# Atrous attention on one core: two PSUM banks for the weighted values, the output transpose moved behind the transposed scores, and the projection with its input in two half-precision parts

## The chip, the cores and the metric

One core of one Trainium2 chip runs the whole kernel. The metric is the device time of one launch in microseconds (us), as the median of several runs.

## What is computed

The input x is 4 images of 256 channels, 64 x 64 pixels. The reference, cut to what matters here:

```python
qh = q.reshape(B, num_heads, hd, H, W)                    # 8 heads of 32 channels
kp = _unfold3(k, r).reshape(B, num_heads, hd, 9, H, W)    # 3 x 3 neighbours at distance r
attn = jax.nn.softmax(jnp.einsum('bnchw,bnckhw->bnkhw', qh, kp) * scale, axis=2)
vp = _unfold3(v, r).reshape(B, num_heads, hd, 9, H, W)
out = jnp.einsum('bnkhw,bnckhw->bnchw', attn, vp)
...
t1 = tx + _window_attn(n1, qkv1_w, proj1_w, proj1_b, NUM_HEADS, 1)   # likewise r = 2, r = 3
cat = concatenate([xc1, t1, t2, t3, pool]); tr = relu(bn(conv1x1(cat, tc_trans_w)))
tr = tr + mlp(ln(tr))                                      # 1x1, depthwise 3x3, 1x1
return x + ...
```

A group norm stands ahead of it. The projection of each attention and its share of tc_trans are folded into one 256 x 256 matrix per dilation, comp_w.

## The kernel before

Every image goes through the same stages, in a loop over 4 images: group norm and `front` (layer norm and the parts that need no attention), `attention`, `layer_norm2`, and the MLP in strips of 8 rows. The change touches the attention alone, and the set-up of its weights.

**Attention.** The three dilations (r = 1, 2, 3) are cut into 25 strips: 8 of r = 1, 8 of r = 2, each with 8 blocks, and 9 of r = 3, each with 9 blocks. A block is 8 x 8 queries of one lattice of pixels and the 10 x 10 keys around them. That is 209 blocks for one image, 836 in all. Each engine walks the same iterations n = 0, 1, ..., each with its own stage of several blocks, and semaphores tie the stages together:

- TensorE (PE), iteration n: `scores(n)` (4 matmuls into bank n % 2), `turn_max(n-1)` (transposes the row maxima), the projections of the strip before if this block has them, `weigh(n-4)` (12 matmuls, weights times values, into bank 6), `turn_out(n-5)` (transposes the normalised output, fp32, into bank 7), `scores_t(n-2)` (8 matmuls, the scores with keys on partitions, into bank 4 or 5), and then at most one task of `make`.
- ScalarE (ACT), iteration n: `high_part` of the task made in iteration n-1, `copy_max(n-1)`, `copy_out(n-5)` (bank 7 into the strip buffer attn, fp32), `exps(n-2)` (two exponentials, one stored in fp16, one in fp32).
- VectorE (DVE), iteration n: `take_max(n)`, `low_part` of the task of iteration n-1, `add` of the projections, `normalise(n-4)` (a reciprocal and two multiplications out of bank 6 into an).
- GpSimd (POOL), iteration n: `low_weights(n)` (fp32 exponential minus its fp16 part) and `gather(n+5)` (two copies of the keys).
- SyncE (SP) issues the transfers: `queries_apart` (4 for the first, 12 for the second query task of a strip), `values_out` (2 for each value task) and `values_in(n+4)` (1 for each block, which waits for an older `weigh`).

**Tasks.** `make_tasks` plans 196 tasks for one image: k (key), v (value), q (query) and p (projection). A k, v or q task is 6 fp16 matmuls of 512 columns (12 of 256 for v), into bank 2 or 3 in turn. Its input and weights are in two fp16 parts, a high one and a low one, and three of the four products of the parts are taken. A p task is 2 fp32 matmuls of 512 columns. FIRST_CHUNKS says how many chunks of keys and values of r = 1 are made ahead of the first block, in `BEFORE`; MADE_AHEAD how many blocks ahead of its first reader a task has to be made; PROJECT_AT the block of a strip in which both p tasks of the strip before are done. A block with projections takes no other task. With the plan as it is, the blocks of two neighbouring strips of r = 1 carry `q q k v k P v k` and `q q v k v P k v`, where P is both projections; blocks 122, 123 and 124 all carry a v, and blocks of the last six strips carry nothing besides q and P.

A task is free for the bank two tasks later when `low_part` (or `add`) has read it. The two buffers vstage of a v task are free again when the transfers of the v task two before have landed.

The waits around the change, as `weigh` and `turn_out` have them:

```python
pe.wait_ge(norm_done, nth(b, n))      # weigh(n): normalise(n-1) has read bank 6
pe.wait_ge(norm_done, nth(b, n + 1))  # turn_out(n): normalise(n) is done
pe.wait_ge(at_copied, nth(b, n))      # turn_out(n): copy_out(n-1) has read bank 7
```

Of the kernel before, what the change touches and what calls it, by code (L numbers as in the profile page):

```python
# [113 lines left out]
FIRST_CHUNKS = 3  # L114

MADE_AHEAD = 6

NOT_BEFORE = 33
PROJECT_AT = 5


def make_tasks():

    before = [Task("q", 1, 0, 0), Task("q", 1, 0, 1)]
    by_block, taken = {}, set()
    for st in STRIPS:
        if st.index + 1 < len(STRIPS):
            for t in range(CT):  # L130
                by_block[st.first + t] = [Task("q", STRIPS[st.index + 1].r, st.index + 1, t)]
        taken |= {st.first, st.first + 1} | ({st.first + PROJECT_AT} if st.index else set())
# [24 lines left out]
    return before, by_block  # L157
# [6 lines left out]
PROJECT_BY_BLOCK = {st.first + PROJECT_AT: st.index - 1 for st in STRIPS[1:]}  # L164
for _n in range(NB):
    if _n in PROJECT_BY_BLOCK:
        ALL += [Task("p", STRIPS[PROJECT_BY_BLOCK[_n]].r, PROJECT_BY_BLOCK[_n], t) for t in range(CT)]
        BY_BLOCK.setdefault(_n, [])
    ALL += BY_BLOCK.get(_n, [])
# [57 lines left out]
def build(nc, x, wqkv, wproj, wtrans, wconv, wpool, wc1, wc2, wdw, vecs, hvecs, consts, out):  # L227
    with ExitStack() as ctx:
# [11 lines left out]
        comp_w = sb("comp_w", [P, 3, 2, C])  # L240
# [25 lines left out]
        work = sb("work", [P, NV * VROW + 2 * 2 * VROW + 2 * 512 + 2 * 512 + 2 * PAIRS * HD + 2 * CHUNK + 2 * NKB * PAIRS * NK // 2 + CT * NBMAX * NQ])  # L266
# [12 lines left out]
        pb = [work[0:NK, o + i * 512:o + (i + 1) * 512] for i in range(2)]  # L279
        o += 2 * 512  # L280
        ph = [work[0:NK, o + i * 512:o + (i + 1) * 512].bitcast(F16).rearrange("p (s n) -> p s n", s=2) for i in range(2)]
        o += 2 * 512
        an = work[:, o:o + 2 * PAIRS * HD].rearrange("p (i j c) -> p i j c", i=2, j=PAIRS)
        o += 2 * PAIRS * HD
        attn = work[:, o:o + 2 * CHUNK].rearrange("p (a r w) -> p a r w", a=2, r=CH_ROWS)
        o += 2 * CHUNK
# [31 lines left out]


# [72 lines left out]
        qd_zero, weights_low = sem("qd_zero"), sem("weights_low")  # L392
# [40 lines left out]
        def query_views(task, bank_, dst):  # L433
# [12 lines left out]
            return out  # L446

# [134 lines left out]
        def _(pool):  # L582
# [79 lines left out]
            def low_weights(b, n):  # L662

                pool.wait_ge(exp_done, nth(b, n + 1))
                pool.wait_ge(pv_ready, nth(b, max(n - 1, 0)))
                pool.sem_inc(pool_passed, 1)
                nc.gpsimd.tensor_tensor(ph[n % 2][:, 1], pb[n % 2], ph[n % 2][:, 0], ALU.subtract).then_inc(weights_low, 1)  # L667
# [60 lines left out]
        def _(pe):  # L728
# [147 lines left out]
            def weigh(b, n):  # L876
# [3 lines left out]
                pe.wait_ge(norm_done, nth(b, n))  # L880
                for j in range(PAIRS):
                    for m, (s0, s1) in enumerate([(0, 0), (0, 1), (1, 0)]):
                        last = mm(bank[6][:, j * 65:(j + 1) * 65], ph[n % 2][:, s0, j * P:(j + 1) * P], vb[n % NV][:, s1, j, :],  # L883
                                  start=(m == 0), stop=(m == 2))
                last.then_inc(pv_ready, 1)

            def turn_out(b, n):
                pe.wait_ge(norm_done, nth(b, n + 1))
                pe.wait_ge(at_copied, nth(b, n))
                nc.tensor.transpose(bank[7][:, 0:P], an[:, n % 2].rearrange("p j c -> p (j c)"), ident).then_inc(at_ready, 1)  # L890

            def make(b, task):
# [26 lines left out]
            def attention(b):  # L919
# [4 lines left out]
                for n in range(NB + 5):  # L924
# [132 lines left out]
        def _(dve):  # L1057
            for q in (stats, g_ready, pool_done, tb3_done, rs_done, n_done, n1_high, n1_done, acc_init, *freed, max_done,
# [52 lines left out]
            for i in range(3):  # L1111
                v.tensor_copy(comp_w[:, i].rearrange("p e c -> p (e c)"), bank[i][:, :])
# [119 lines left out]
            def normalise(b, n):  # L1232
                o_ = bank[6][:, 0:PAIRS * 65].rearrange("p (j c) -> p j c", j=PAIRS)
# [8 lines left out]
                last.then_inc(norm_done, 1)  # L1242

# [27 lines left out]
            def attention(b):  # L1271
# [7 lines left out]
                for n in range(NB + 5):  # L1279
# [105 lines left out]
        def _(act):  # L1385
# [64 lines left out]
            def exps(b, n):  # L1450
                act.wait_ge(st_ready, nth(b, n + 1))
                act.wait_ge(pv_ready, nth(b, max(n - 1, 0)))
                fn(ph[n % 2][:, 0], bank[4 + n % 2][0:NK, :], ACT.Exp, scale=HD ** -0.5)  # L1453
                fn(pb[n % 2], bank[4 + n % 2][0:NK, :], ACT.Exp, scale=HD ** -0.5).then_inc(exp_done, 1)  # L1454
# [9 lines left out]
            def copy_out(b, blk):  # L1464
# [3 lines left out]
                if blk.turn == 0 and st_.index:  # L1468
                    for t in range(CT):
                        task = FIND["p", 0, st_.index - 1, t]  # L1470
                        act.wait_ge(made[task.index % 2], bank_count(b, task))
                a = blk.col + blk.skip * st_.r
                fn(attn[:, :, :, a:blk.col + (QB - 1) * st_.r + 1:st_.r],  # L1473
                   bank[7][:, 0:P].rearrange("p (e y x) -> p e y x", e=2, y=QB)[:, :, :, blk.skip:], ACT.Copy).then_inc(at_copied, 1)
# [24 lines left out]
            def attention(b):  # L1499
# [7 lines left out]
                for n in range(NB + 5):  # L1507
# [4 lines left out]
                    if 0 <= n - 5 < NB:  # L1512
                        copy_out(b, BLOCKS[n - 5])
# [83 lines left out]
SETUP_LINKS = 17  # L1597
# [70 lines left out]
```

## Time and profile before

| | |
|---|---|
| median of 3 runs | 5024.95 us (5024.91 to 5030.35) |
| the profiled execution, its own time | 5029.95 us |
| its span in the profile | 5028.1 us |
| granted TensorE clock, mean | 0.93 |
| busy share PE / DVE / ACT / POOL | 81% / 73% / 62% / 58% |
| chain of waits, by engine | PE 47%, DVE 15%, issue 15%, ACT 14% |

The busy shares are averages over stages with different limits. The first block of the first image starts at 262 us, the next stage at about 894 us, so the attention takes some 630 us of each image, four times over, about half of the span. The other half is untouched. A line such as L883 is the line of kernel.py that issues the instruction. The columns of the tables are named ahead of the rows below.

### The profile page before, as it was taken

To read this page: it belongs to the slowest core of one execution; us is meant where nothing else is said; L and a number is where in the kernel's file an instruction comes from. 1 tells how busy PE (TensorE), PEld (TensorE's weight loads), DVE (VectorE), ACT (ScalarE), POOL (GpSimd) and SP (SyncE) were. 2 spreads that over 40 slices of the span, in tenths; PEclk is the share of its full clock that TensorE was granted. 3 is DMA by queue.
4 is the path that set the end of the run, shared out by engine and by line. 5 is a ranking of instruction groups with operands and counts; after the bars stand their busy time and mean duration, and the time that the engine had idled before them with its cause. 6 is when DMAs were issued, how large, how long until landed. Compare 5 with 4: busy or idle time off the path is not lost.

```text
span 5028.1 us, 114078 instructions
## 1 busy us (share of the span) xinstructions
PE 4084.9 (81%) x35576; PEld 2460.1 (49%) x35576; DVE 3654.9 (73%) x7343; ACT 3097.6 (62%) x5980; POOL 2912.2 (58%) x3717
## 2 busy tenths in 40 slices
PE   2889888699488988779958998877985799886897
PEld 2366666344236665534424666653332466664343
DVE  4667766599677776569967776757996677665898
ACT  0478778455258877745535887864543588786454
POOL 1356668366336666746633666765662466685565
PEclk6999999899799999989979999999997999999998
DMA  4044433000114433300012443320001244332000
GB/s 157 13 91 94 92 84 78 36 25 25 57 26 96 91 90 85 86 22 25 25 48 46 92 92 92 82 79 12 25 25 48 60 93 92 89 82 66 21 25 22
DMA packets 474256, 313.22 MB, mean 62 GB/s; under 512 B 264932, under 2 KB 453344, under 8 KB 470240
## 3 DMA queue, kind: packets, MB, share of 16 engines
q1 hardware_dynamic: 473696, 306.31, 24.2%
q8 instruction: 283, 4.64, 0.4%
q14 instruction: 277, 2.27, 0.1%
HBM read 148.18 MB, written 74.60 MB: 44 GB/s over the span
## 4 chain that ended last, share of the span: by engine, by line
PE 47%; DVE 15%; issue 15%; ACT 14%; POOL 4%; SPq 2%; DMA 2%; DVEq 0%; ACTq 0%; POOLq 0%
PE bank L1013 7%; PE bank L1026 6%; PE bank L900 6%; PE bank L997 5%; PE bank L915 5%; DVE bank L1350 4%; PE bank L883 3%; ACT keys L1491 3%; DVE keys L1252 2%; ACT work L1454 2%; ACT work L1453 2%; POOL work L667 2%; ACT room L1460 2%; PE bank L830 2%; PE bank L811 2%
## 5 line engine op out<-in xcount | busy, mean ns | idle before, releaser
L667 POOL TENSOR_TENSOR work<-work 100x512 f16<-100x512 f32 x836 | 965.5, 1155 | 766.9 <-ACT work L1454 422.7
L1350 DVE SCALAR_TENSOR_TENSOR bank<-keys,dw_w,bank 128x512 f32<-128x512 f32 (+2 forms) x1696 | 1176.5, 704 | 99.5 <-PE bank L1013 45.7
L1230 DVE TENSOR_REDUCE mx<-bank 128x4 bf16<-128x400 f32 x836 | 479.9, 574 | 302.6 <-PE bank L856 287.9
L915 PE MATMUL bank<-n,qkv_w 128*128 128x512 f16 x2352 | 585.7, 387 | 71.7 <-DVE n L1217 40.1
L883 PE MATMUL bank<-work 100*128 100x65 f16 x10032 | 447.9, 194 | 227.2 <-DVE work L1240 157.4
L1013 PE MATMUL bank<-keys,room 128*128 128x512 f16 (+1 forms) x2304 | 544.0, 382 | 12.7 <-POOL keys L606 12.4
L883 PEld LDWEIGHTS bank<-work 100*128 100x128 f16 x10032 | 381.6, 97 | 343.5 <-issue 275.8
L1026 PE MATMUL bank<-room,keys 128*128 128x512 f16 (+2 forms) x1728 | 417.2, 383 | 158.7 <-POOL room L613 152.3
L1453 ACT ACTIVATE work<-bank 100x512 f16<-100x512 f32 x836 | 495.3, 593 | 28.2 <-PE bank L873 20.1
L1240 DVE TENSOR_TENSOR work<-bank,rec 64x128 f32<-64x128 f32 x1672 | 482.9, 289 | 40.4
L1460 ACT ACTIVATE room<-bank 4x512 f16<-4x512 bf16 x836 | 492.5, 589 | 20.2
L655 POOL COPY work<-keys 128x400 f16<-128x400 f16 x836 | 442.4, 529 | 97.6 <-DVE keys L1252 97.6
L1454 ACT ACTIVATE work<-bank 100x512 f32<-100x512 f32 x836 | 497.0, 595 | 0.0
L1577 ACT ACTIVATE room<-bank,hvec 128x512 f16<-128x512 f32 (+2 forms) x288 | 184.2, 639 | 493.8 <-DVE bank L1350 491.9
L1473 ACT ACTIVATE work<-bank 128x128 f32<-128x128 f32 (+2 forms) x836 | 248.1, 297 | 356.0 <-PE bank L890 330.4
L613 POOL TENSOR_TENSOR room<-room 128x512 f16<-128x512 f32 (+2 forms) x288 | 302.5, 1051 | 269.3 <-ACT room L1578 268.9
L658 POOL COPY work<-keys 64x400 f16<-64x400 f16 x836 | 442.6, 529 | 0.0
L900 PE MATMUL bank<-work,comp_w 128*128 128x512 f32 x800 | 393.6, 625 | 58.3 <-DVE work L1256 33.5
L997 PE MATMUL bank<-n,work 128*128 (+1 forms) x1536 | 402.1, 402 | 20.8 <-DVE n L1307 20.8
L1013 PEld LDWEIGHTS bank<-keys,room 128*128 128x128 f16 x2304 | 226.8, 99 | 292.0 <-POOL keys L606 18.0
L1252 DVE TENSOR_TENSOR keys<-bank,keys 64x512 f16<-64x512 f32 x384 | 265.7, 692 | 127.5 <-ACT keys L1491 123.2
L915 PEld LDWEIGHTS bank<-n,qkv_w 128*128 128x128 f16 x2352 | 216.7, 100 | 277.5 <-issue 60.6
(161 smaller groups left out, 7827.4 us busy)
## 6 DMA issues: line engine op xcount, KB each, us to landing
work<-vimg SPq DMA_DIRECT2D x836, 101.6 KB
vimg<-work SPq DMA_DIRECT2D x384, 130.0 KB, 2.6
room<-work SPq DMA_DIRECT2D x512, 64.0 KB, 2.0
room<-work SPq DMA_DIRECT2D x288, 72.0 KB, 2.1
g<-x_dram SPq DMA_DIRECT2D x8, 2048.0 KB, 10.0
room<-work SPq DMA_DIRECT2D x512, 32.0 KB, 2.0
room<-x_dram SPq DMA_DIRECT2D x56, 256.0 KB, 3.0
out_dram<-room SPq DMA_DIRECT2D x56, 256.0 KB, 2.1
```

The lines of the kernel that those rows point to most:

```text
L667: nc.gpsimd.tensor_tensor(ph[n % 2][:, 1], pb[n % 2], ph[n % 2][:, 0], ALU.subtract).then_inc(weights_low, 1)
L883: last = mm(bank[6][:, j * 65:(j + 1) * 65], ph[n % 2][:, s0, j * P:(j + 1) * P], vb[n % NV][:, s1, j, :], start=(m == 0), stop=(m == 2))
L900: last = mm(to[:, :], comp_w[:, task.r - 1, hp, task.part * P:(task.part + 1) * P], attn[:, hp].rearrange("p r w -> p (r w)"), start=(hp = ...
L915: last = mm(to[:, :], qkv_w[:, s0, task.r - 1, k, col:col + P], n1[:, s1, k, y:y + (QB - 1) * r + 1:r, :], start=(m == 0), stop=(m == 5))
L997: last = mm(bank[3 + m % 2][:, :], c1_w[:, s0, k, j * P:(j + 1) * P], n1[:, s1, k, bass.ds(s * CH_ROWS + m // HT * CH_ROWS, CH_ROWS), :], ...
L1013: last = mm(tap_bank[j][:, k0 * W:k1 * W], diag[:, j, k, s0, :], hb16[j % 2][:, s1, k0:k1, k:k + W], start=(i + k == 0), stop=(i == 2 and ...
L1026: last = mm(bank[5 + t][:, k0 * W:k1 * W], c2_w[:, s0, j, t * P:(t + 1) * P], h2h[m % 2][:, s1, k0 * W:k1 * W], start=(j == 0 and i == 0), ...
L1240: last = v.tensor_tensor(an[q, n % 2], o_[q, :, HD * hp:HD * hp + HD], rec[q, n % 2, :].unsqueeze(2).to_broadcast([NQ, PAIRS, HD]), ALU.mult)
L1350: last = v.scalar_tensor_tensor(sums, win, dw_w[:, m, k:k + 1], sums, ALU.mult, ALU.add)
L1453: fn(ph[n % 2][:, 0], bank[4 + n % 2][0:NK, :], ACT.Exp, scale=HD ** -0.5)
L1454: fn(pb[n % 2], bank[4 + n % 2][0:NK, :], ACT.Exp, scale=HD ** -0.5).then_inc(exp_done, 1)
L1460: fn(qe[blk.strip.index % 2][MAXROW:MAXROW + PAIRS, :, blk.turn, :], bank[n % 2][MAXROW:MAXROW + PAIRS, 448:448 + P // 2].bitcast(BF16).un ...
```

## The change

- `weigh` writes bank 6 or bank 7 in turn (pv_out), and `turn_out` writes columns 320 to 447 of the same bank (turned). `weigh(n)` waits for at_low of block n-2, no longer for norm_done of block n-1; `turn_out` no longer waits for at_copied.
- On PE the order in an iteration becomes `scores(n)`, `turn_max(n-1)`, one projection if the block has one, `scores_t(n-2)`, `turn_out(n-6)`, `weigh(n-5)`, task. `weigh` and `turn_out` work one block later than before, and there is one iteration more at the end (NB + 6).
- The buffers of the weights, pb and ph, are three each instead of two, and the waits of `exps` and `low_weights` on `weigh` reach one block further back.
- attn is two buffers (strips in turn), each with a high and a low fp16 part. `copy_out` writes the high part. A new DVE instruction for each block, `low_out(n-6)`, subtracts it from the PSUM columns and stores the low part; it stands ahead of `normalise(n-5)` on DVE.
- comp_w is split into two fp16 parts in the set-up (3 subtractions more), and a p task is 6 fp16 matmuls of 512 columns.
- The two p tasks of a strip go to two neighbouring blocks (PROJECT_AT 5 becomes 6, and 7), one each; `add` likewise. FIRST_CHUNKS 3 becomes 4, MADE_AHEAD 6 becomes 5. Worked through `make_tasks`, every strip of r = 1 from the second, and every strip of r = 2, then carries `q q k v k v P P`; no block between two tasks is free there; 18 tasks stand in `BEFORE` instead of 14; and 33 blocks of r = 3 carry no task, where before 47 did.
- The scratch for dynamic transfers is set to 2048.

```diff
-FIRST_CHUNKS = 3
-MADE_AHEAD = 6
+FIRST_CHUNKS = 4
+MADE_AHEAD = 5
-PROJECT_AT = 5
+PROJECT_AT = 6
...
-PROJECT_BY_BLOCK = {st.first + PROJECT_AT: st.index - 1 for st in STRIPS[1:]}
+PROJECT_BY_BLOCK = {st.first + PROJECT_AT + t: (st.index - 1, t) for st in STRIPS[1:] for t in range(CT)}
...
+        pv_out = [bank[6 + i][:, 0:PAIRS * 65] for i in range(2)]
+        turned = [bank[6 + i][:, 320:320 + P] for i in range(2)]
...
             def low_weights(b, n):
-                pool.wait_ge(pv_ready, nth(b, max(n - 1, 0)))
+                pool.wait_ge(pv_ready, nth(b, max(n - 2, 0)))
...
             weigh:
-                pe.wait_ge(norm_done, nth(b, n))
+                pe.wait_ge(at_low, nth(b, max(n - 1, 0)))
...
             turn_out:
                 pe.wait_ge(norm_done, nth(b, n + 1))
-                pe.wait_ge(at_copied, nth(b, n))
...
             make, a p task:
-                    pe.wait_ge(at_copied, nth(b, STRIPS[task.at].blocks[-1].index + 1))
-                    for hp in range(2):
-                        last = mm(to[:, :], comp_w[:, task.r - 1, hp, task.part * P:(task.part + 1) * P],
-                                  attn[:, hp].rearrange("p r w -> p (r w)"), start=(hp == 0), stop=(hp == 1))
+                    pe.wait_ge(at_low, nth(b, STRIPS[task.at].blocks[-1].index + 1))
+                    for m, (s0, s1, hp) in enumerate(terms):
+                        last = mm(to[:, :], comp_w[:, s0, task.r - 1, hp, task.part * P:(task.part + 1) * P],
+                                  attn[task.at % 2][:, s1, hp].rearrange("p r w -> p (r w)"), start=(m == 0), stop=(m == 5))
...
             PE, one iteration:
-                        for t in range(CT):
-                            make(b, FIND["p", 0, PROJECT_BY_BLOCK[n], t])
-                    if 0 <= n - 4 < NB:
-                        weigh(b, n - 4)
-                    if 0 <= n - 5 < NB:
-                        turn_out(b, n - 5)
+                        make(b, FIND["p", 0, *PROJECT_BY_BLOCK[n]])
                     if 0 <= n - 2 < NB:
                         scores_t(b, BLOCKS[n - 2])
+                    if 0 <= n - 6 < NB:
+                        turn_out(b, n - 6)
+                    if 0 <= n - 5 < NB:
+                        weigh(b, n - 5)
...
+            def low_out(b, blk):
+                dve.wait_ge(at_copied, nth(b, blk.index + 1))
+                v.tensor_tensor(in_strip(blk, 1), turned_out(blk), in_strip(blk, 0), ALU.subtract).then_inc(at_low, 1)
...
             DVE, one iteration:
-                        for t in range(CT):
-                            add(b, FIND["p", 0, PROJECT_BY_BLOCK[n], t])
-                    if 0 <= n - 4 < NB:
-                        normalise(b, n - 4)
+                        add(b, FIND["p", 0, *PROJECT_BY_BLOCK[n]])
+                    if 0 <= n - 6 < NB:
+                        low_out(b, BLOCKS[n - 6])
+                    if 0 <= n - 5 < NB:
+                        normalise(b, n - 5)
...
             exps:
-                act.wait_ge(pv_ready, nth(b, max(n - 1, 0)))
+                act.wait_ge(pv_ready, nth(b, max(n - 2, 0)))
...
             copy_out:
-                fn(attn[:, :, :, a:blk.col + (QB - 1) * st_.r + 1:st_.r],
-                   bank[7][:, 0:P].rearrange("p (e y x) -> p e y x", e=2, y=QB)[:, :, :, blk.skip:], ACT.Copy).then_inc(at_copied, 1)
+                fn(in_strip(blk, 0), turned_out(blk), ACT.Copy).then_inc(at_copied, 1)
```

## Rows read from the trace of the kernel before

**Rows 1.** The page, costliest groups, `copy_out`: xcount, busy us, mean ns, idle before.
```profile
L1473 ACT ACTIVATE work<-bank 128x128 f32<-128x128 f32 (+2 forms) x836 | 248.1, 297 | 356.0 <-PE bank L890 330.4
```
**Rows 2.** Windows, attention of image one: busy (count) per engine, clock, DMA share, GB/s.
```profile
262.00:894.00 632.00, 545.42 (x6681) 396.57 (x6679) 431.47 (x1158) 497.22 (x1066) 432.95 (x620) 0.98 0.38 86
```
**Rows 3.** Timeline of PE, scores of blocks 24, 40, 173, 182: start, us, line.
```profile
337.72 0.35 PE L856 MATMUL bank<-work,room 96*128 96x100 f16 x4
...
388.10 0.35 PE L856 MATMUL bank<-work,room 96*128 96x100 f16 x4
...
790.91 0.35 PE L856 MATMUL bank<-work,room 96*128 96x100 f16 x4
...
813.18 0.34 PE L856 MATMUL bank<-work,room 96*128 96x100 f16 x4
```
**Rows 4.** Timeline of PE, a block without a wait, then one behind a key task.
```profile
385.59 0.35 PE L856 MATMUL bank<-work,room 96*128 96x100 f16 x4
...
389.41 0.53 PE L883 MATMUL bank<-work 100*128 100x65 f16 x12 [0.91 <-DVE work L1240]
...
390.37 1.46 PE L915 MATMUL bank<-n,qkv_w 128*128 128x512 f16 x6
391.66 0.34 PE L856 MATMUL bank<-work,room 96*128 96x100 f16 x4
```
**Rows 5.** Timeline of ACT and DVE in the same stretch.
```profile
385.79 1.21 ACT L1491 ACTIVATE keys<-bank 64x512 f16<-64x512 f32 x2
...
387.03 1.40 DVE L1252 TENSOR_TENSOR keys<-bank,keys 64x512 f16<-64x512 f32 x2 [0.48 <-ACT keys L1491]
388.46 0.18 DVE L1235 RECIPROCAL rec<-bank 128x4 f32<-128x4 f32 x1
...
389.30 0.57 DVE L1230 TENSOR_REDUCE mx<-bank 128x4 bf16<-128x400 f32 x1
```
**Rows 6.** Timeline of PE, projections of r = 1, the block behind, and projections of r = 3.
```profile
402.96 1.93 PE L900 MATMUL bank<-work,comp_w 128*128 128x512 f32 x4
...
409.19 0.53 PE L883 MATMUL bank<-work 100*128 100x65 f16 x12 [0.39 <-DVE work L1240]
...
868.55 3.67 PE L900 MATMUL bank<-work,comp_w 128*128 128x512 f32 x8
```
**Rows 7.** Timeline, the longest stall of the attention: three value tasks in a row.
```profile
659.11 0.60 ACT L1485 ACTIVATE work<-bank 128x512 f16<-128x512 f32 x1 [7.92 <-DMA vimg<-work]
...
660.55 3.78 PE L900 MATMUL bank<-work,comp_w 128*128 128x512 f32 x4 [7.45 <-DVE work L1256]
```
**Rows 8.** Groups by line and shape, DVE, attention: xcount, busy us, mean ns, idle.
```profile
L1260 DVE TENSOR_TENSOR work<-bank,work 128x192 f16<-128x192 f32 x54 | 15.9, 350 | 3.6 <-ACT work L1496 3.5
L1260 DVE TENSOR_TENSOR work<-bank,work 128x256 f16<-128x256 f32 x32 | 12.1, 419 | 1.0
```
**Rows 9.** Timeline of ACT, blocks of r = 3 without a task.
```profile
708.65 0.59 ACT L1460 ACTIVATE room<-bank 4x512 f16<-4x512 bf16 x1
...
710.51 0.59 ACT L1460 ACTIVATE room<-bank 4x512 f16<-4x512 bf16 x1
```
**Rows 10.** Timeline of SP's queue: the transfers' issue for one strip.
```profile
296.67 2.58 SPq L515 DMA_DIRECT2D room<-work  x4
...
299.29 5.09 SPq L521 DMA_DIRECT2D room<-work  x8
304.50 1.65 SPq L534 DMA_DIRECT2D work<-vimg  x2
306.27 1.34 SPq L500 DMA_DIRECT2D vimg<-work  x2
```
**Rows 11.** Timeline of PE, tasks ahead of the first block: two neighbouring key tasks.
```profile
242.71 1.47 PE L915 MATMUL bank<-n,qkv_w 128*128 128x512 f16 x6 [1.40 <-DVE keys L1252]
...
246.91 1.47 PE L915 MATMUL bank<-n,qkv_w 128*128 128x512 f16 x6 [1.42 <-DVE keys L1252]
```

More of the change, by code:

```diff
@@ L131, in make_tasks @@
                 by_block[st.first + t] = [Task("q", STRIPS[st.index + 1].r, st.index + 1, t)]
-        taken |= {st.first, st.first + 1} | ({st.first + PROJECT_AT} if st.index else set())
+        taken |= {st.first, st.first + 1} | ({st.first + PROJECT_AT + t for t in range(CT)} if st.index else set())
     waiting = []
@@ L163 @@
 BEFORE_N = len(BEFORE)
-PROJECT_BY_BLOCK = {st.first + PROJECT_AT: st.index - 1 for st in STRIPS[1:]}
+PROJECT_BY_BLOCK = {st.first + PROJECT_AT + t: (st.index - 1, t) for st in STRIPS[1:] for t in range(CT)}
 for _n in range(NB):
     if _n in PROJECT_BY_BLOCK:
-        ALL += [Task("p", STRIPS[PROJECT_BY_BLOCK[_n]].r, PROJECT_BY_BLOCK[_n], t) for t in range(CT)]
+        ALL.append(Task("p", STRIPS[PROJECT_BY_BLOCK[_n][0]].r, *PROJECT_BY_BLOCK[_n]))
         BY_BLOCK.setdefault(_n, [])
@@ L277, in build @@
         o += 2 * 2 * VROW
[L279 to L282, printed above, removed]
+        pb = [work[0:NK, o + i * 512:o + (i + 1) * 512] for i in range(3)]
+        o += 3 * 512
+        ph = [work[0:NK, o + i * 512:o + (i + 1) * 512].bitcast(F16).rearrange("p (s n) -> p s n", s=2) for i in range(3)]
+        o += 3 * 512
         an = work[:, o:o + 2 * PAIRS * HD].rearrange("p (i j c) -> p i j c", i=2, j=PAIRS)
         o += 2 * PAIRS * HD
-        attn = work[:, o:o + 2 * CHUNK].rearrange("p (a r w) -> p a r w", a=2, r=CH_ROWS)
-        o += 2 * CHUNK
+        attn = [work[:, o + i * 2 * CHUNK:o + (i + 1) * 2 * CHUNK].bitcast(F16).rearrange("p (s a r w) -> p s a r w", s=2, a=2, r=CH_ROWS) for i in range(2)]
+        o += 2 * 2 * CHUNK
         KBW = PAIRS * NK // 2
@@ L391, in build @@
         pv_ready, rec_done, norm_done, at_ready, at_copied = sem("pv_ready"), sem("rec_done"), sem("norm_done"), sem("at_ready"), sem("at_copied")
-        qd_zero, weights_low = sem("qd_zero"), sem("weights_low")
+        qd_zero, weights_low, at_low = sem("qd_zero"), sem("weights_low"), sem("at_low")
         hot_in = sem("hot_in")
@@ L446, in query_views, with in_strip, turned_out @@
             return out
+        def in_strip(blk, s):
+            st_ = blk.strip
+            return attn[st_.index % 2][:, s, :, :, blk.col + blk.skip * st_.r:blk.col + (QB - 1) * st_.r + 1:st_.r]
+        def turned_out(blk):
+            return turned[blk.index % 2].rearrange("p (e y x) -> p e y x", e=2, y=QB)[:, :, :, blk.skip:]
         def walk_mlp(eng, b, strip):
@@ L923, in attention @@
                     make(b, task)
-                for n in range(NB + 5):
+                for n in range(NB + 6):
                     if n < NB:
@@ L1057, in _ @@
         def _(dve):
-            for q in (stats, g_ready, pool_done, tb3_done, rs_done, n_done, n1_high, n1_done, acc_init, *freed, max_done,
+            for q in (at_low, stats, g_ready, pool_done, tb3_done, rs_done, n_done, n1_high, n1_done, acc_init, *freed, max_done,
                       rec_done, norm_done, tap_done, res_done, fin_done, rs2_done,
@@ L1111, in _ @@
             for i in range(3):
-                v.tensor_copy(comp_w[:, i].rearrange("p e c -> p (e c)"), bank[i][:, :])
+                last = v.tensor_copy(comp_w[:, 0, i].rearrange("p e c -> p (e c)"), bank[i][:, :])
+            link(last)
+            for i in range(3):
+                v.tensor_tensor(comp_w[:, 1, i].rearrange("p e c -> p (e c)"), bank[i][:, :], comp_w[:, 0, i].rearrange("p e c -> p (e c)"), ALU.subtract)
             v.tensor_tensor(bias0, bank[3][:, 0:CT], V["tc_trans_b"], ALU.add)
@@ L1278, in attention @@
                     low_part(b, task)
-                for n in range(NB + 5):
+                for n in range(NB + 6):
                     if n < NB:
@@ L1467, in copy_out @@
                 act.wait_ge(at_ready, nth(b, n + 1))
[L1468 removed]
+                if blk.turn == 0 and st_.index > 1:
                     for t in range(CT):
[L1470 removed]
+                        task = FIND["p", 0, st_.index - 2, t]
                         act.wait_ge(made[task.index % 2], bank_count(b, task))
[L1472 to L1474 removed]
+                fn(in_strip(blk, 0), turned_out(blk), ACT.Copy).then_inc(at_copied, 1)
             def high_part(b, task):
@@ L1506, in attention @@
                     high_part(b, task)
-                for n in range(NB + 5):
+                for n in range(NB + 6):
                     for task in BY_BLOCK.get(n - 1, []):
@@ L1511, in attention @@
                         copy_max(b, BLOCKS[n - 1])
-                    if 0 <= n - 5 < NB:
-                        copy_out(b, BLOCKS[n - 5])
+                    if 0 <= n - 6 < NB:
+                        copy_out(b, BLOCKS[n - 6])
                     if 0 <= n - 2 < NB:
```

20 lines of the change are left out of this document (10 added, 10 removed).

## The prediction, made before the changed kernel was run

> **What bounds the kernel now.** I read the page first: TensorE is the busiest engine, but the share is a mean over stages, and the change touches the attention alone. So the windows of that stage come next. In image one it is 632 us long, and in it PE is busy 545 us, ACT 497, DVE 431 and POOL 433 [rows 2]. Four engines are within a third of each other; no single one explains the length. That sends me to the timeline, block by block.
>
> Two neighbouring strips of r = 1, blocks 24 to 39, take 388.10 - 337.72 = 50.4 us [rows 3], 25.2 a strip. A block that waits for nothing takes 388.10 - 385.59 = 2.51 us, of which the task is 391.66 - 390.37 = 1.29 and the rest 1.2 [rows 3, 4]. There PE is the bound. A block two after a key task takes 391.66 - 388.10 = 3.56, because `weigh` stands idle for `normalise` [rows 4]. The other engines show why [rows 5]: the key task ends at 385.59, ACT's `high_part` starts 0.2 later, DVE's `low_part` 1.24 after that and takes 1.43 with the handover, `normalise` stands behind it and takes 0.84, and `weigh` starts 0.11 later. That is 3.82, and PE arrives after 2.75: 1.07 lost. The pair of fp32 projections costs PE about 3.5 us (the row of 3.67 without the pipeline's tail of some 0.2) and, in r = 1, a wait of about 0.9 between the two and 0.5 in the block behind [rows 6]. So PE works 8 x 1.21 + 6 x 1.29 + 3.5 = 20.9 us in a strip and waits 4.3.
>
> In the last six strips most blocks have no task. One takes 710.51 - 708.65 = 1.86 us at best [rows 9]: copy_max, copy_out and two exponentials back to back on ACT; up to 2.04 elsewhere. A strip there takes 813.18 - 790.91 = 22.3 us [rows 3]. Once in each image three value tasks in a row wait for their buffers: ACT idles 7.9 us, and the projection behind it takes 3.78 instead of 1.93 [rows 6, 7].
>
> **PE's work.** A projection becomes six fp16 matmuls like any task, 1.29. A strip is 8 x 1.21 + 8 x 1.29 = 20.0 us instead of 20.9. This alone is worth little: 0.9 x 24 strips x 4 images is about 85 us.
>
> **What is added.** `low_out` runs 836 times on DVE. No row is 128 wide; of the same kind (PSUM minus SBUF, stored in fp16) are 350 ns for 192 elements and 419 for 256 [rows 8], 1.08 ns an element, so 281 ns for 128, and 0.31 with the handover. Bounds: 0.15 if the latency overlaps with the neighbours, 0.42 if it costs as much as the 256-wide row. I take 0.31, as it has to wait for nothing once it is at the head. `copy_out` keeps its shape, 297 ns [rows 1]. The same fit gives 0.70 for 512 elements, so DVE's load in a strip is 8 x (0.60 for take_max + 0.31 + 0.84) + 2 x 1.43 for keys + 6 x about 0.73 for v, q and projections, 21.2 us. It was 18.7. DVE passes PE.
>
> ACT's load is 8 x 1.86 + 2 x 1.24 for keys + 4 x about 0.65, 20.0 us. SP issues 2 x 2.58 + 5.09 + 4 x 1.65 + 2 x 1.34 = 19.5 us of transfers in a strip [rows 10], and `values_in` now waits for a `weigh` one block later. All four fit under 22, none with much room. POOL needs 433 / 209 = 2.1 a block [rows 2] and gains a buffer, so it stays behind.
>
> A page of the Trainium skill bears on `low_out` (SBUF — State Buffer, "Who interferes with whom"): VectorE and GpSimd share a port pair by an exclusive lock, but a VectorE instruction with at most one SBUF input, outside the two-port modes, does not contend. The rows of that kind, 419 ns beside a POOL busy two thirds of the time [rows 2, 8], show no stretching. With contention the sum would be that of the slow rival below, without it the sum stands.
>
> **The waits, one strip walked through.** I start at the first query block and take each start as the latest of what it waits for, with the durations above. (1) Behind the first key task: `low_out` lengthens DVE's chain to 3.82 + 0.31 = 4.13, but `scores_t`, 0.44, now stands ahead of `turn_out`, so PE arrives at 2.51 + 0.24 + 0.44 = 3.19. 0.95 lost, as good as before. (2) Behind the second key task the first projection stands ahead of `turn_out` and covers the same wait; yet the projection itself waits for at_low of the last block of the strip before, whose `low_out` is behind the keys' `low_part`: 0.6 lost. (3) Behind the second projection there is no task between `weigh` and the next `turn_out`. The new ring turn_out, copy_out, low_out, normalise takes 0.34 + 0.31 + 0.31 + 0.84 + 0.1 = 1.9, and PE has 1.2 of work in it: 0.7 lost, 0.85 as DVE comes late out of the projections. (4) Query and value blocks: DVE 2.5, PE 2.5, nothing lost. Sum 20.0 + 0.95 + 0.6 + 0.85 = 22.4 us a strip, against 25.2: 2.8 less.
>
> In blocks without a task the ring of 1.9 is as long as ACT's 1.86 to 2.0, so they stay at about 1.92. A strip with `q q` and `P P` and five such blocks is 2 x 2.55 + 2 x 2.5 + 5 x 1.92 = 19.7 instead of 22.3.
>
> **The sum for one image.**
> - 14 strips of r = 1 and 2 behind the first two: 14 x 2.8 = 39 less. The stall of the three value tasks goes, as no value tasks are neighbours now: 7.9 idle and 1.9 of the projection's longer run, 10 less. Five blocks of r = 2 that had no task get one: 5 more. 44 less.
> - The first two strips: start-up waits remain, 1.5 less.
> - The first three strips of r = 3 take the tasks pushed back, 5 or so: 0. The last six: 5 x 2.6 + 2.4 = 15.4 less.
> - Four more tasks ahead of the first block: two key tasks there are 246.91 - 242.71 = 4.2 us apart, with the value task between them [rows 11], bound by the chain through ACT and DVE. Nothing else runs there, so all of it shows: 8.4 more. The drain has one iteration more and cheaper projections: 1 more.
> - Longer query passes of r = 2: 1 more.
>
> 50.5 less, times 4 images 202. The set-up gets three subtractions and a link, 2 us more, once. So 200 less than the profiled execution's 5030 is 4830. The median of the runs is 5 below it: 4825.
>
> **Rivals.**
> - *The stalls go too* (faster). If the chain of DVE overlaps more than I count, a strip nears PE's and ACT's 20.0. Half of the 2.4 of stalls gone is 16 x 1.2 x 4 = 77 less: 4750. For it: a block in r = 1 runs at exactly 2.51 when nothing is late [rows 4]. Against: DVE's 21.2 is above that by itself.
> - *Two late engines meet* (slower than forecast). SP has 19.5 of 22.4, ACT 20.0, DVE 21.2. If `low_out` costs 0.42, that is 836 x 0.11 = 92 more: 4920. If SP's bursts of 12 transfers delay vstage, 1 us a strip, 4 x 24 x 1 = 96 more, the same. For it: that buffer is waited for [rows 7]. Against: the value tasks of a strip are then 8 blocks from the second before.
> - *`low_out` blocks the ring* (slower than before). It lies in series between copy_out and normalise in every block. If each is held up by POOL's subtraction or by the order on DVE, to 0.7, it costs 836 x 0.39 = 326: 5150. It cancels the gain of 200 from 0.31 + 0.24 = 0.55 on. Against: 350 and 419 ns for larger pieces [rows 8].
> - *The change doesn't pay* (no change): the same mechanism near 0.55.
>
> **How the numbers follow.** The forecast (4785 to 4880) has 0.50, the faster rival (below 4785) 0.20, the two late engines (4880 to 5010) 0.22, no change 0.03, blocked ring 0.05. Within 0.2%, some 10 us, a measurement of this kernel can't tell a change from none. Faster 0.92, same 0.03, slower 0.05. The range holds the forecast, most of the faster rival and the two late engines up to 4925: 4745 to 4925.
>
> **What the profile after would show.** `low_out` x836 at some 0.28 us, idle before it short. Projections x1200 at 0.38 like the key tasks. Two neighbouring strips of r = 1 at 44.8 us. The wait of PE on `normalise` now ahead of `turn_out` and not of `weigh`, longest behind the first key and the second projection. No wait of 7.9 us on the value transfers. Last strips at 19.7. The first block of an image 8.4 us later after the front. I am wrong if `low_out` is well above 0.3, if SP's issue becomes what ends ACT's idle time, or if a strip stays above 24.

## The result and the profile after

| | before | after |
|---|---|---|
| median | 5024.93 us (5020.21 to 5030.35, 4 runs) | 4825.83 us (4818.14 to 4830.37, 4 runs) |
| span of the profiled execution | 5028.1 us | 4824.6 us |
| granted TensorE clock, mean | 0.93 | 0.933 |

The ratio is 0.9602, 95% interval 0.9585 to 0.9619: 199 us faster, within 1 us of the forecast of 4825. That closeness is partly luck, as the terms below show.

The page of the changed kernel, busy time (share of the span) and instructions; then the window of the attention of image one up to 842 us, with the columns of [rows 2]:

```profile
PE 3954.2 (82%) x35976; PEld 2411.4 (50%) x35976; DVE 3846.2 (80%) x8182; ACT 3111.3 (64%) x5980; POOL 2914.5 (60%) x3717
```
```profile
262.00:842.00 580.00, 512.82 (x6778) 385.01 (x6778) 478.28 (x1367) 501.95 (x1066) 434.17 (x620) 0.99 0.41 94
```

PE has 33 us less work than in [rows 2], ACT 5 more, DVE 47 more, POOL 1 more, and the stage is 52 us shorter. PE's idle time fell from 87 to 67 us, ACT's from 135 to 78, DVE's from 201 to 102. Over the whole stage DVE did not become the engine with the most work: it is below PE and ACT.

The timeline of PE, `scores` of blocks 24, 40, 173 and 182, to be held against [rows 3]:

```profile
336.98 0.35 PE L867 MATMUL bank<-work,room 96*128 96x100 f16 x4
...
380.48 0.35 PE L867 MATMUL bank<-work,room 96*128 96x100 f16 x4
...
740.33 0.34 PE L867 MATMUL bank<-work,room 96*128 96x100 f16 x4
...
761.45 0.34 PE L867 MATMUL bank<-work,room 96*128 96x100 f16 x4
```

Two strips of r = 1 take 43.5 us instead of 50.4, 21.74 each. The last strips take 21.1 instead of 22.3. The waits inside a strip, again on PE; the brackets hold the idle time and what ended it:

```profile
338.18 0.33 PE L900 MATMUL bank<-matc,work 128*128 128x128 f32 x1 [0.35 <-DVE work L1252]
...
348.88 0.33 PE L900 MATMUL bank<-matc,work 128*128 128x128 f32 x1 [0.59 <-DVE work L1252]
...
354.02 1.46 PE L910 MATMUL bank<-work,comp_w 128*128 128x512 f16 x6 [0.42 <-DVE work L1259]
355.31 0.39 PE L881 MATMUL bank<-room,work 128*100 128x128 f16 x4
```

These are the three waits of the prediction, in their places: `turn_out` behind the second projection, `turn_out` behind the first key task, and the first projection on at_low. A block without a wait is 2.47 us; these blocks are 0.56, 0.81 and 0.58 longer. That is some 0.2 more than the idle time in the brackets, as the idle time is counted from the modelled end of the matmuls in front: six of them are shown with 1.46 us, though the next can start after 1.29. A projection is 355.31 - 354.02 = 1.29. On DVE, in the block behind the key task (to be held against [rows 5]):

```profile
346.39 1.40 DVE L1269 TENSOR_TENSOR keys<-bank,keys 64x512 f16<-64x512 f32 x2 [0.47 <-ACT keys L1507]
347.82 0.29 DVE L1259 TENSOR_TENSOR work<-bank,work 128x128 f16<-128x128 f32 x1
348.02 0.17 DVE L1247 RECIPROCAL rec<-bank 128x4 f32<-128x4 f32 x1
```

`low_out` lasts 0.29, as forecast, but the reciprocal starts 0.20 after it: the end of one lies under the start of the next. The groups by line of the whole launch (count, busy us, mean ns, idle before), two of the page, for [rows 1] and the new line, and that of the projections:

```profile
L1490 ACT ACTIVATE work<-bank 128x128 f16<-128x128 f32 (+2 forms) x836 | 274.6, 328 | 173.4 <-PE bank L900 157.8
L1259 DVE TENSOR_TENSOR work<-bank,work 128x128 f16<-128x128 f32 (+2 forms) x836 | 270.3, 323 | 145.6 <-ACT work L1490 131.6
```
```profile
L910 PE MATMUL bank<-work,comp_w 128*128 128x512 f16 x1200 | 298.3, 386 | 39.8 <-DVE work L1259 39.7
```

The means of 323 and 328 ns are above 0.29 because of the other dilations (last section). The waits of the whole launch (total us, times, longest), first of PE, then of ACT on the value transfers, where [rows 7] had 7.9 at once and the whole launch 57.5:

```profile
PE bank L900 <- DVE work L1252: 158.8, 291, 1.2
...
PE bank L910 <- DVE work L1259: 39.7, 96, 0.9
```
```profile
ACT work L1501 <- DMA vimg<-work: 18.7, 8, 3.0
```

The kernel before had these waits of `weigh`, on `normalise` and on POOL's `low_weights`:

```profile
PE bank L883 <- DVE work L1240: 157.4, 243, 1.3
...
PE bank L883 <- POOL work L667: 69.0, 143, 1.1
```

So PE waits for `normalise` as long as before in sum, 158.8 us and 157.4. In image one it waits less in the strips of r = 1 and 2 (15.3 instead of 27.8) and more in those of r = 3 (25.3 instead of 11.8). The wait on POOL, in image one nearly all in the strips of r = 3 (13 to 14 of 15 us), is gone: `weigh` comes one block later, and there is a third buffer of the weights.

### The profile page after: what moved, and what is told of

Its sections match the earlier page's. It is cut to its first block, busy times and chain, and to the rows that moved or that the text cites. A ratio compares the mean times of both kernels' runs of the same rounds, so it can differ in the third digit from the quotient of the medians.

```text
span 4824.6 us, 114850 instructions
## 1 busy us (share of the span) xinstructions
PE 3954.2 (82%) x35976; PEld 2411.4 (50%) x35976; DVE 3846.2 (80%) x8182; ACT 3111.3 (64%) x5980; POOL 2914.5 (60%) x3717
## 4 chain that ended last, share of the span: by engine, by line
PE 44%; DVE 17%; ACT 17%; issue 12%; SPq 5%; DMA 3%; POOL 2%; DVEq 0%; ACTq 0%; POOLq 0%
PE bank L1022 8%; PE bank L1035 6%; PE bank L925 6%; PE bank L1006 6%; DVE bank L1368 4%; PE bank L910 3%; DVE keys L1269 3%; ACT room L1478 3%; ACT work L1472 3%; ACT keys L1507 3%; ACT work L1490 2%; SPq L526 2%; PE bank L894 2%; ACT work L1471 2%; SPq L532 2%
## 5 line engine op out<-in xcount | busy, mean ns | idle before, releaser
L1022 PE MATMUL bank<-keys,room 128*128 128x512 f16 (+1 forms) x2304 | 544.5, 382 | 12.2 <-POOL keys L617 11.8
L1035 PE MATMUL bank<-room,keys 128*128 128x512 f16 (+2 forms) x1728 | 406.4, 375 | 162.8 <-POOL room L624 156.4
L1252 DVE TENSOR_TENSOR work<-bank,rec 64x128 f32<-64x128 f32 x1672 | 482.7, 289 | 44.8
L894 PEld LDWEIGHTS bank<-work 100*128 100x128 f16 x10032 | 420.3, 98 | 10.9 <-issue 0.8
L1490 ACT ACTIVATE work<-bank 128x128 f16<-128x128 f32 (+2 forms) x836 | 274.6, 328 | 173.4 <-PE bank L900 157.8
L1259 DVE TENSOR_TENSOR work<-bank,work 128x128 f16<-128x128 f32 (+2 forms) x836 | 270.3, 323 | 145.6 <-ACT work L1490 131.6
L900 PE MATMUL bank<-matc,work 128*128 128x128 f32 x836 | 252.5, 302 | 158.9 <-DVE work L1252 158.8
```

What stands on the lines that cost most here:

```text
L894: last = mm(pv_out[n % 2][:, j * 65:(j + 1) * 65], ph[n % 3][:, s0, j * P:(j + 1) * P], vb[n % NV][:, s1, j, :], start=(m == 0), stop=(m = ...
L1022: last = mm(tap_bank[j][:, k0 * W:k1 * W], diag[:, j, k, s0, :], hb16[j % 2][:, s1, k0:k1, k:k + W], start=(i + k == 0), stop=(i == 2 and ...
L1035: last = mm(bank[5 + t][:, k0 * W:k1 * W], c2_w[:, s0, j, t * P:(t + 1) * P], h2h[m % 2][:, s1, k0 * W:k1 * W], start=(j == 0 and i == 0), ...
L1252: last = v.tensor_tensor(an[q, n % 2], o_[q, :, HD * hp:HD * hp + HD], rec[q, n % 2, :].unsqueeze(2).to_broadcast([NQ, PAIRS, HD]), ALU.mult)
```

## The experiments

What was open after the result: which of the edits carries the 199 us, and whether the terms are right or only their sum. Theory A is the prediction's: PE's work, the stalls of a strip, the value buffers. Each kernel below starts from the changed one unless it says otherwise; medians are to be held against 4825.8 (after) and 5024.9 (before), and the ratios are to the kernel before, run on the same chip.

**e1: the projection in fp32 again.** `low_out` falls away, all else stays.

```diff
-comp_w = sb("comp_w", [P, 2, 3, 2, C], F16)
+comp_w = sb("comp_w", [P, 3, 2, C])
-low_out(b, BLOCKS[n - 6])
```

> The changed kernel (4826 us) with the projection back in fp32: attn is two fp32 buffers, no low_out, the waits on at_low are waits on at_copied, comp_w in fp32. Banks, order and plan stay. Theory A (what pays are the waits; the half-precision parts only trade 0.86 us of PE a strip for 2.5 us of DVE): a strip of r = 1 takes about 22.1 us instead of 21.7, as PE works 20.6 in it, the wait behind the first key task falls from 0.8 to about 0.5, and the wait of the projection for the last block of the strip before shrinks by low_out's 0.2. The time is 4826 to 4880. Rival B (PE's saved work is what pays): 0.86 x 24 x 4 = 83 us slower at least, 4905 or more. Rival C (low_out's load on DVE costs more than the fp32 passes did): faster than 4826.

Measured 4825.4 us, ratio 0.9604 (0.9587 to 0.9620): the same as the changed kernel. A strip of r = 1 is 22.0, the last strips are 20.65. PE's saving is real: a block with an fp32 projection and no wait takes 2.95 instead of 2.47, some 0.95 a strip. So is its price: without `low_out` the idle time before `turn_out` falls from 0.59 and 0.35 to 0.39 and 0.21, and the whole of the waits in a strip from 1.95 to 1.26. In this order of work the half-precision projection is worth nothing. Its set-up costs too: the first block starts 2.4 us earlier in e1.

**e2: both projections in one block.**

```diff
-PROJECT_BY_BLOCK = {st.first + PROJECT_AT + t: (st.index - 1, t) for st in STRIPS[1:] for t in range(CT)}
+PROJECT_BY_BLOCK = {st.first + PROJECT_AT: st.index - 1 for st in STRIPS[1:]}
```

> The changed kernel with both projections of a strip in one block again (the seventh), in fp16; banks, order, low_out, FIRST_CHUNKS and MADE_AHEAD stay. Theory A (spreading them lets DVE and ACT work at PE's pace): the second projection waits for low_part of the task before it, and the block after the pair pays the ring, about 1 us a strip more, plus the value tasks that come close together again wait for their buffers some 5 to 10 us once in an image: 4826 + 96 + 30 = about 4950, at least 4900. Rival B (PE's work alone counts): PE does the same work, 4826 within 20.

Measured 5026.7, ratio 1.0006 (0.9996 to 1.0015): the whole gain is gone, 201 us, where about 124 were expected to go. The timeline of PE and the waits of ACT:

```profile
336.80 1.46 PE L910 MATMUL bank<-work,comp_w 128*128 128x512 f16 x6
...
339.45 1.47 PE L910 MATMUL bank<-work,comp_w 128*128 128x512 f16 x6 [1.20 <-DVE keys L1270]
```
```profile
ACT work L1503 <- DMA vimg<-work: 72.6, 16, 7.0
```

Two things came back. The second projection needs the bank that the key task before it still holds, and waits 1.2 us for `low_part`: the block takes 5.1 us, and the strips 24.8 and 23.8 in turn. And the planner, which may give a block with projections no task, pushes value tasks together: ACT waits up to 7.0 for the transfers, and blocks 110 and 126 take 12.4 and 12.5 us.

**e3: banks, buffers and order only** (e1 and e2 together; FIRST_CHUNKS and MADE_AHEAD stay as changed, so their price is in it).

> The two edits of the first two runs together: two banks, the new order on PE and the stage later, three weight buffers, but fp32 projections together in one block and no low_out (FIRST_CHUNKS 4 and MADE_AHEAD 5 as changed). Theory A: banks and order alone do little, as the wait behind a key task in the kernel before is made by DVE's chain of high_part, low_part and normalise, which stays; scores_t ahead of it gives 0.44 for each of 4 such waits in two strips, some 12 x 2 x 0.44 x 4 = 42 us at most: 4980 to 5025. Rival D (the bank was the bottleneck: weigh and normalise took turns on bank 6): most of the 200 us is here, 4860 to 4900.

Measured 4985.7, ratio 0.9928 (0.9912 to 0.9945), as theory A has it. The wait of `weigh` on POOL is gone here already, and the last strips take 21.3 to 21.6 us, where the changed kernel takes 21.1 to 21.4: their gain belongs mostly to the banks, buffers and order. With the projections in one block the half-precision parts cost 5026.7 - 4985.7 = 41 us; with the projections apart they cost nothing (e1). So spreading the projections is worth 160 in fp32 and 201 in half-precision parts.

**e4: `low_out` twice.** A first copy of it goes to a buffer that nobody reads.

> The changed kernel with low_out's subtraction done twice for each block, the first time into a spare tile that nobody reads (the work is more than the reference needs, the output the same). Theory A (DVE and the ring through low_out set the pace): each of 836 costs the 0.21 us that low_out takes from start to the reciprocal's start, up to 0.3: 4826 + 176 to 251 = 5000 to 5075. Rival E (DVE has slack that takes it up; PE is the bound at 2.47 a block): less than 60 us more, below 4890.

Measured 4901.1, ratio 0.9754 (0.9738 to 0.9771): 75 us for 836 instructions, 0.09 each: well under the 176 to 251 of theory A, and above the 60 of rival E, so neither holds as put. The timeline of DVE shows what one costs it:

```profile
341.92 0.29 DVE L1260 TENSOR_TENSOR spare<-bank,work 128x128 f16<-128x128 f32 x1
342.13 0.28 DVE L1261 TENSOR_TENSOR work<-bank,work 128x128 f16<-128x128 f32 x1
342.33 0.17 DVE L1248 RECIPROCAL rec<-bank 128x4 f32<-128x4 f32 x1
```

0.21 and 0.20 from start to start, and less than half of that reaches the end. A strip of r = 1 grows by 0.8, the last ones by 0.4 to 2.1.

**e5: the old order on PE.** `scores_t` goes behind `turn_out` and `weigh` again.

```diff
-scores_t(b, BLOCKS[n - 2])
 turn_out(b, n - 6)
 weigh(b, n - 5)
+scores_t(b, BLOCKS[n - 2])
```

> The changed kernel with turn_out and weigh ahead of scores_t in an iteration of PE, as before; all else as changed. Theory A (order matters where PE waits for normalise): PE comes to turn_out 0.44 us earlier, so the wait of 0.8 behind the first key task and that of 0.56 behind the second projection grow by 0.44 each; about 0.9 x 22 strips x 4 = 80 us slower than 4826, 4880 to 4920. Rival F (exps follow copy_out on ACT either way, and weigh waits elsewhere): 4826 within 15.

Measured 4935.3, ratio 0.9827 (0.9811 to 0.9843): 109 us, more than the 54 to 94 expected. A strip of r = 1 grows by 1.15, the last strips from 21.1 or 21.4 to between 21.9 and 23.5. The 0.44 of `scores_t` ahead of `turn_out` is cover for the wait on `normalise`: that wait rises from 158.8 us (291 times) to 268.2 (368 times).

The prices of undoing one edit do not add up to the gain: 201 for the spreading (e2) and 109 for the order (e5) are more than 199. So part of the gain hangs on both together. What the two banks alone are worth, and what the spreading alone is worth in the kernel before, was not run.

**e6: `low_part` behind `normalise` on DVE**, that of every task and not of the keys alone. It tests the prediction's reading of the first wait.

> The changed kernel with low_part moved behind low_out and normalise in an iteration of DVE. Theory A (the wait of 0.8 us behind the first key task and that of 0.58 ahead of the first projection both come from low_part of a key task standing in DVE's queue ahead of low_out and normalise): both go, 1.2 x 19 strips x 4 = 91 us faster than 4826, 4725 to 4760. Rival G (low_part then frees the bank too late, and the next task waits for it): no gain, 4810 or more.

Measured 5204.9, ratio 1.0361 (1.0343 to 1.0378): 445 us above theory A, 379 above the changed kernel. Rival G is right. The waits of PE:

```profile
PE bank L910 <- DVE keys L1269: 144.7, 72, 2.5
PE bank L910 <- DVE work L1273: 108.2, 72, 1.9
```

The wait on `normalise` went down (100.1 us instead of 158.8), but a task's bank is freed so late that the projections at the front of a block stand waiting for it, up to 2.5 us. `low_part` stands in two chains at once: that of the quotient and that of the task banks. Not all of the loss is waiting. The granted clock between 330 and 760 us is 0.91 to 0.94, where the changed kernel has 1.00, and PE's busy time is 4100.9 us instead of 3954.2 for the same instructions.

**e7: each projection where the other tasks stand**, at the end of its block instead of ahead of `scores_t`.

```diff
-if n in PROJECT_BY_BLOCK: make(b, FIND["p", 0, *PROJECT_BY_BLOCK[n]])
 scores_t; turn_out; weigh
+if n in PROJECT_BY_BLOCK: make(b, FIND["p", 0, *PROJECT_BY_BLOCK[n]])
```

> The changed kernel with each projection at the end of PE's iteration, where the other tasks stand, and add one iteration later on DVE, behind low_part. Theory A: the projection no longer waits for at_low of the last block of the strip before (0.58 a strip), and there is a task between weigh and the next turn_out behind the projections as well (0.56): 1.1 x 24 x 4 = 105 us faster than 4826, 4710 to 4750. In the first projection's block the first key's wait takes that cover's place if it isn't hidden any more: then 0.8 comes back, and the gain is 30, 4795.

Measured 4811.4, ratio 0.9576 (0.9560 to 0.9592): 14 us below the changed kernel, with intervals that overlap, and above both times expected (4710 to 4750, and 4795). The waits on at_low and behind the second projection are gone, and both key tasks now cost 0.8: most strips of r = 1 take 21.4. But the second strip takes 28.1 instead of 24.2, and the seventh and eighth 23.6 and 23.1 instead of 21.8 and 21.9. Why was not looked into.

**e8: e6 and e7 together.**

> The two edits of the two runs before this one together: low_part and add last on DVE, projections where the other tasks stand on PE. Theory A: nothing in a strip of r = 1 waits beyond PE's 2.47 a block; a strip takes 20 us instead of 21.75: 1.75 x 20 x 4 = 140 us faster than 4826, 4670 to 4710. Rival: ACT, with 20.0 us of work in a strip, or DVE, with about 20.5, holds it at 20.6 or more: 4720 to 4760.

Measured 4864.4, ratio 0.9682 (0.9666 to 0.9699): 104 us above the rival's range too. Behind each key task the timeline of PE now has

```profile
352.71 1.47 PE L925 MATMUL bank<-n,qkv_w 128*128 128x512 f16 x6 [0.73 <-DVE keys L1269]
```

which is the bank's chain once more: 0.73 where the quotient's chain had cost 0.59.

**e9: the kernel before, with no two value tasks in neighbouring blocks.** One edit in the planner.

> The kernel before with one edit: the planner gives no value task to the block behind another value task. The kernel before loses, once in each image, 7.9 us on ACT and 1.9 us more in the projection behind it, where three value tasks stand in a row. If the row of three is the cause, four times about 10 us come off the 5024: some 4985, and no wait of ACT on the value transfers above 3 us. The rival (the transfers are late for a reason that does not hang on the neighbours, such as SP's load over the whole strip) gives 5010 to 5030, with the long wait moved to another block.

Measured 4987.4, ratio 0.9934 (0.9917 to 0.9950), as expected. The strip with the stall takes 24.0 us instead of 33.4, and the wait is

```profile
ACT work L1490 <- DMA vimg<-work: 18.7, 8, 2.9
```

**e10: e2 with the same edit.**

> The changed kernel with both projections in one block (half-precision parts) and no two value tasks in neighbouring blocks. It splits the 200 us that were lost when the projections were put together: the long waits of blocks 110, 117, 126 and 134 were about 24 us an image over a block without them. If they come from neighbouring value tasks, 80 to 96 us of the 200 come back: 4930 to 4950, and the rest is the block of two projections itself. If the waits stay, the time stays at 5010 to 5030, and the row of value tasks was not their cause.

Measured 4950.0, ratio 0.9857 (0.9840 to 0.9873), as expected. Of the 201 us that spreading is worth, 77 are the value tasks, and 124 the block of two projections.

**e11: e7 with `normalise` first on DVE**, then `low_part`, `add`, `low_out`.

> Projections where the other tasks stand, and on DVE take_max, normalise, low_part, add, low_out in this order, so that the quotient no longer stands behind the keys' low_part. The wait of 0.8 us behind each key task should go from turn_out, in its place weigh waits about 0.3 for low_out: a strip of 20.9 us instead of 21.4, 4763 for the whole. The rival (the longer stay of the task's bank and of the next take_max moves the wait to scores_t or to make, as it did when low_part stood last) gives 4800 or more, and it is named by a wait of PE on low_part or on copy_max.

Measured 4823.6, ratio 0.9609 (0.9593 to 0.9625): the time is in the rival's range (4800 or more), for another reason. The strip is 21.4 as in e7, and PE's wait has only moved:

```profile
349.72 0.53 PE L894 MATMUL bank<-work 100*128 100x65 f16 x12 [0.62 <-DVE work L1259]
```

Neither sign of the rival (a wait on `low_part` or on `copy_max`) is there. It is `low_out`, which was priced at 0.3 and costs 0.62: it stands behind 1.4 us of `low_part`, and `weigh` waits for it.

**e12: e7 with the keys' `low_part` in two pieces**, the second behind `normalise`.

```diff
+low_part(b, task, (0,) if task.kind == "k" else (0, 1))
 add; low_out; normalise
+if task.kind == "k": low_part(b, task, (1,))
```

> Projections where the other tasks stand, and the keys' low_part (1.43 us, two instructions of about 0.7) in two pieces: the first where it stands, then low_out and normalise, and the second piece last. The quotient then ends 0.7 us earlier in a block behind a key task, and the task's bank is freed 0.7 earlier than with the whole low_part last. If what remains at the key tasks is the length of this one piece of work in front of the ring or of the bank, the wait of 0.8 falls to 0.2 or less at both key tasks: a strip of 20.3 to 20.9 us instead of 21.4, 4755 to 4785 for the whole. The rival (DVE's load as a whole sets the strip, not its order) gives 4800 to 4820: the three other orders of DVE all ended at 4811 or above.

Measured 4806.7, ratio 0.9569 (0.9556 to 0.9582): the fastest of all, 19 us below the changed kernel, but not the 25 to 55 below e7 that were expected; e7 and e12 can't be told apart by their intervals. By its time alone it falls to the rival, that DVE's load and not its order sets the strip (4800 to 4820). In a strip without another wait the two key tasks cost 0.5 and 0.25 instead of 0.8 each, the blocks behind them 0.25, and the strip takes 21.0. What came instead is in the timeline of PE and of SP's queue, and in the waits of PE:

```profile
339.54 0.34 PE L867 MATMUL bank<-work,room 96*128 96x100 f16 x4 [0.63 <-DMA room<-work]
```
```profile
328.72 2.58 SPq L526 DMA_DIRECT2D room<-work  x4
331.34 5.08 SPq L532 DMA_DIRECT2D room<-work  x8
```
```profile
PE bank L900 <- DVE work L1252: 92.9, 205, 1.2
...
PE bank L867 <- DMA room<-work: 44.8, 47, 2.1
```

The wait on `normalise` fell from the 158.8 us of the changed kernel to 92.9. The wait of a strip's first `scores` on the query transfers rose from 17.1 us (20 times) to 44.8 (47 times): SP issues the second 12 of them from 328.72 to 336.42, PE reaches the strip at 338.91, and the last lands at 339.54, 3.1 us after its issue. In a strip without that wait, 21.0 instead of e7's 21.4 with the same work on DVE, the order matters, and that speaks against the rival. SP looks like the next bound, with its 19.5 us of issue a strip [rows 10]; no run tests it.

## Why the prediction was right, and where it was not

Term by term, us of one image less (forecast, then measured in image one from the starts of `scores`):

| term | forecast | measured |
|---|---|---|
| tasks ahead of the first block | -8.4 | -7.9 |
| first two strips | 1.5 | 5.9 |
| the 14 strips behind them | 43 | 48.6 |
| first three strips of r = 3 | 0 | 1.6 |
| last six strips | 15.4 | 7.6 |
| drain | -1 | -3.0 |
| sum | 50.5 | 52.8 |

The 43 is the prediction's 44 less 1 for the longer query passes. The 7.9 holds the set-up too, which the prediction had apart, at 2: e1, without the new part of the set-up, starts its first block 2.4 us earlier. By that the tasks themselves cost an estimated 5.5, not 8.4.

The misses of 4.4, 5.6 and 1.6 on one side and 7.8 and 2.0 on the other nearly cancel. That the sum came out within 3 us of an image is luck.

**The mechanism holds.** The strip is PE's work plus three waits, at the places named. 8 x 2.47 + 0.81 + 0.58 + 0.56 = 21.7 is the measured strip. The two projections apart remove the longest block, and evenly spaced value tasks remove the stall: 10 forecast, 9.5 in e9, in the strip of [rows 7]. In the changed kernel that strip is 10.0 shorter in all, where the stall and a strip's 2.8 together would have given 12.8.

**The strip was mis-sized by 0.7** (22.4 against 21.74). PE's own work is 0.24 of it, 8 x 2.47 = 19.76 for the 20.0 of rounded terms. The waits are the other 0.45: 0.81, 0.58 and 0.56 for 0.95, 0.6 and 0.85. The step that failed there is "281 ns for 128, and 0.31 with the handover": a `low_out` takes DVE only 0.20, and it stands in the chain of each wait. By the Trainium skill (VectorE: DVE Perf Modes, "Two Vector instructions with no wait between them"), a vector instruction that is held starts only when every earlier one has finished, so one that is not held may start before; the trace agrees, with 0.29 of duration and 0.20 between starts. The prediction had a lower bound of 0.15 for such an overlap and passed over it. "DVE passes PE" holds in a strip of r = 1, but by 0.3 and not by 1.2: in the two strips DVE waits 3.3 of 43.5 us, which leaves 20.1 a strip (21.2 forecast), against PE's 19.8.

**The last six strips were mis-sized by a half.** The step is "a strip with `q q` and `P P` and five such blocks is 2 x 2.55 + 2 x 2.5 + 5 x 1.92 = 19.7". Measured: 3.24 + 2.47 for the query blocks, 2.93 + 2.46 for the projections, and 2.0 for each of the five others. The forecast had 2.55, 2.5 and 1.92. ACT's 1.86 to 2.0 was read from the kernel before, but here `copy_out` takes 0.39 where it took 0.34:

```profile
740.21 0.39 ACT L1490 ACTIVATE work<-bank 128x128 f16<-128x128 f32 x1
```

In the blocks without a task ACT works nearly without a pause, 1.87 to 2.09 us a block. The ring itself was not mis-sized: the next `copy_out` starts at 742.14, 1.93 behind this one, and `low_out`, 0.38 long, takes DVE 0.23. POOL, put down as "stays behind", works in stretches without a pause, some 2.1 us a block:

```profile
762.97 1.15 POOL L678 TENSOR_TENSOR work<-work 100x512 f16<-100x512 f32 x1
764.07 0.55 POOL L666 COPY work<-keys 128x400 f16<-128x400 f16 x1
764.57 0.55 POOL L669 COPY work<-keys 64x400 f16<-64x400 f16 x1
```

Which of ACT, POOL and the ring holds a block at 2.0 was not separated. And the first query block and the first projection keep the waits of the ring of the block before:

```profile
741.71 0.33 PE L900 MATMUL bank<-matc,work 128*128 128x128 f32 x1 [0.53 <-DVE work L1252]
```

That wait is `low_out`'s: in e1, without it, the first query block takes 2.46 or 2.47 in all of the last strips that have one. The prediction had only 0.1 for waits in the query blocks and none in the projections. It had also put the wait of `weigh` on POOL at nothing in the kernel before, where it is 69.0 us of the launch. That wait went and one on `normalise` came in these strips, which gained 1.2 each and not 2.6.

**First two strips, drain.** The start-up waits that I left standing went in part (24.2 instead of 29.5 in the second strip); the drain's longer chain cost 3 instead of 1. Neither was looked into further.

**The sum over the images.** 4 x 52.8 would be 211; the span fell by 203.5. The attentions from first to last block are 614.8, 614.9, 613.2 and 614.5 us before, and 551.1, 552.1, 552.9 and 554.4 after: 64, 63, 60 and 60 less. From the last block of an image to the first of the next, drain and tasks ahead together, it takes 7.4, 14.7 and 11.1 us more. Why the images differ is open.

**The rivals.** *The stalls go too*: no, PE still waits 158.8 us for `normalise` and 39.7 for at_low. *Two late engines meet*: not at this size; e4 shows what it would cost, 75 us for 0.20 more per block. *`low_out` blocks the ring*: no; of its idle time of 145.6 us, 131.6 is DVE waiting for `copy_out`, 0.16 a block. *The change doesn't pay*: only its half-precision part (e1). That part was costed at 0.9 a strip on PE, "about 85 us", and the longer waits gave it all back; the prediction's sum did not separate the two, so it could not show this.

Left open: `weigh` waits for `low_out` (e11), and both use one bank. Without that wait the bank would be written by PE while DVE reads it; that was not tried. The Trainium skill (PSUM — Partial Sum Buffer, "PSUM bank collisions raise a hardware error") asks for such pairs to be ordered by bank and quadrant, not by address; no run here shows what happens otherwise.

## What to carry to other kernels

Look at where short works stand together before making them cheaper: two projections in one block and two value tasks side by side cost 200 us, and a cheaper projection gave nothing. An instruction that stands in two chains (here `low_part`, for the quotient and for the task's bank) can't be moved out of one without lengthening the other, but it can be split. Count an instruction by the time from its start to the next one's, not by its duration, where nothing holds the next. And work a stage out with the shapes that it runs with, and list the waits of every engine in it before calling one "behind".

## What was not expected of the hardware

- A small PSUM minus SBUF subtraction on VectorE lasts 0.28 to 0.29 us and takes the engine 0.20 to 0.21 from start to start, also two of them in a row (e4).
- The same 128x128 copy out of PSUM on ScalarE, into columns 1, 2 or 3 elements apart (r = 1, 2, 3), takes 0.28, 0.28, 0.34 us stored in fp32 and 0.28, 0.33, 0.39 stored in fp16. VectorE's `low_out` takes 0.29, 0.32, 0.38. Halving the bytes made the strided store slower.
